# A GNN, attention and mixture-of-experts layer on one core: another order of steps between the second graph layer and the expert tiles

## The diff under test

**The sums.** ACT's copy is gone. ACT now makes the high part from the high half of the bank alone (`sums_high`: one activation from PSUM). DVE then makes the remainder of that (`sums_rest`, reads PSUM) and adds the low half (`sums_low`, reads PSUM too). The bank is free after `sums_low`. In layer 1 the two DVE steps of a group stand between hot tiles, one after each of two neighbouring tiles; `sums_rest` of the third group stands in the next chunk.

**The order.** From chunk 5 to the tiles the lists of all engines are rewritten. `router` is split (`router`, `router_shares`), so is `slot_places` (`count_members`, `slot_places`) and `second_layer` (`second_add`, `second_stats`). `gap_tanh` uses the Gelu table, so that two table loads are gone. Block 4's square root is replaced by a Newton iteration on DVE (`inverse_root`, 12 small instructions with the shift). Block 4's tokens are transposed ahead of the tiles, in one go, and its last two transposes go to `psC`; its `router` moves to iteration 0, `count_members` to 2, `slot_places` and the shares to 3, `table(2)` to 6; `table(1)` moves from iteration 2 to iteration -2. The three late `add_tokens` stand in iterations 14 and 15. SP loads `b2_rows` after two `xs` instead of before all.

```diff
-                act.copy(sum_place(nth, g)..., sum_parts(g)[:, :, 1, :]).then_inc(sums_out, 1)
-                act.wait_ge(sums_added, SG * nth + g + 1)
-                act.activation(sum_part(0, chunk, g), sum_place(nth, g), ACT.Copy, scale=1.0 / P).then_inc(sums_high_ok, 1)
+                act.activation(sum_part(0, chunk, g)..., sum_parts(g)[:, :, 0, :], ACT.Copy,
+                               scale=1.0 / P).then_inc(sums_high_ok, 1)
...
+            def sums_rest(chunk, nth, g):
+                if SG * nth + g >= 2:
+                    v.wait_ge(sums_low_ok, SG * nth + g - 1)
+                v.wait_ge(sums_high_ok, SG * nth + g + 1)
+                v.scalar_tensor_tensor(sum_place(nth, g)..., sum_parts(g)[:, :, 0, :], 1.0 / P,
+                                       sum_part(0, chunk, g)..., ALU.mult, ALU.subtract).then_inc(sums_rest_ok, 1)
             def sums_low(chunk, nth, g):
-                v.wait_ge(sums_high_ok, SG * nth + g + 1)
-                v.scalar_tensor_tensor(sum_part(1, chunk, g), sum_place(nth, g), 1.0 / P, sum_part(0, chunk, g),
-                                       ALU.mult, ALU.subtract).then_inc(sums_low_ok, 1)
+                v.wait_ge(sums_rest_ok, SG * nth + g + 1)
+                v.scalar_tensor_tensor(sum_part(1, chunk, g)..., sum_parts(g)[:, :, 1, :], 1.0 / P,
+                                       sum_place(nth, g)..., ALU.mult, ALU.add).then_inc(sums_low_ok, 1)
...
+            def inverse_root():
+                v.wait_ge(var_ok, C + 1)
+                st.did(v.tensor_scalar(half, var, -0.5, None, ALU.mult))
+                st.did(v.tensor_scalar(root.bitcast(I32), var.bitcast(I32), -0.5, float(0x5f3759df), ALU.mult, ALU.add))
+                for _ in range(3):
+                    st.wait()
+                    st.did(v.tensor_tensor(step, root, root, ALU.mult))
+                    st.wait()
+                    st.did(v.tensor_tensor(step, step, half, ALU.mult))
+                    st.wait()
+                    st.did(v.scalar_tensor_tensor(root, step, 1.5, root, ALU.add, ALU.mult))
...
             def add_sum(buf, order, i, nth):
-                    pe.wait_ge(sums_added, SG * (nth - 1) + g + 1)
+                    pe.wait_ge(sums_low_ok, SG * (nth - 1) + g + 1)
...
             def token_transposes(c):
+                if c == C - 2:
+                    pe.wait_ge(total_used, 1)
+                if c == C - 1:
+                    pe.wait_ge(second_ok, W * C)
```

More of the change, by code:

```diff
@@ L1135, in _ @@
             table(0)
-            sums_done(7, 2)
+            second_add(4)
+            second_stats(4)
+            token_scale(4)
+            router(3)
+            w2_low()
+            count_members(3)
+            router_shares(3)
+            slot_places(3)
             w1_low(1)
-            second_layer(4)
-            router(3)
-            token_scale(4)
-            slot_places(3)
             for t in range(-2, MOE_TILES):
@@ L1151, in _ @@
                 if t == -2:
-                    v.wait_ge(w_hi_ok, 3)
-                    v.tensor_tensor(w2_lo, w2_raw, w2_hi.bitcast(F32), ALU.subtract).then_inc(w_lo_ok, 1)
+                    total_read(1)
+                    table(1)
+                if t == 0:
+                    router(4)
                 if t >= 0:
@@ L1494, in _ @@
             ranks(1)
-            second_sums(7, 0, 2 * Q)
+            second_sums(7, 1 * Q, 2 * Q)
+            second_sums(7, 2 * Q, 3 * Q)
+            second_sums(7, 3 * Q, 4 * Q)
+            token_transposes(2)
+            second_sums(7, 4 * Q, 5 * Q)
+            logits(2)
             merge_transposed(3)
-            token_transposes(2, range(2 * W))
-            second_sums(7, 2 * Q, 3 * Q)
-            logits(2)
-            second_sums(7, 3 * Q, 4 * Q)
             ranks(2)
@@ L1550, in _ @@
                         m.then_inc(upped, 1)
+                if t == 1:
+                    ranks(4)
+                if t == 4:
+                    totals(2)
                 if t >= 0:
@@ L1658, in sums_high @@
             def sums_high(chunk, nth, g):
-                if SG * nth + g >= 2:
-                    act.wait_ge(sums_low_ok, SG * nth + g - 1)
                 act.wait_ge(summed, SG * nth + g + 1)
-                act.copy(sum_place(nth, g).rearrange("p (d f) -> p d f", f=HID), sum_parts(g)[:, :, 1, :]).then_inc(sums_out, 1)
-                act.wait_ge(sums_added, SG * nth + g + 1)
-                act.activation(sum_part(0, chunk, g), sum_place(nth, g), ACT.Copy, scale=1.0 / P).then_inc(sums_high_ok, 1)
+                act.activation(sum_part(0, chunk, g).rearrange("p (d f) -> p d f", f=HID), sum_parts(g)[:, :, 0, :], ACT.Copy,
+                               scale=1.0 / P).then_inc(sums_high_ok, 1)
             due = {UNITS // 2 - 1: 0, UNITS - 3: 1}
@@ L1725, in w1_high, with w2_high @@
                 act.copy(w1_split[:, 1, part], w1_raw[:, part]).then_inc(w_hi_ok, 1)
+            def w2_high():
+                act.wait_ge(in_w2, 16)
+                act.copy(w2_hi, w2_raw).then_inc(w_hi_ok, 1)
             act.preload_act_table(ACT.Sqrt)
+            second_high(5, 0)
             agg_copy(0)
-            second_high(5, 0)
+            second_high(5, 1)
             std(0)
+            second_high(5, 2)
             tokens(0)
-            second_high(5, 1)
-            second_high(5, 2)
             token_copies(0)
-            act.preload_act_table(ACT.Tanh)
+            second_high(6, 0)
+            agg_copy(1)
+            std(1)
+            act.preload_act_table(ACT.Gelu)
+            tokens(1)
             gap_tanh(0)
-            agg_copy(1)
-            act.preload_act_table(ACT.Sqrt)
-            second_high(6, 0)
-            std(1)
             second_high(6, 1)
-            tokens(1)
+            token_copies(1)
             agg_copy(2)
-            token_copies(1)
+            w1_high(0)
             second_high(6, 2)
-            act.preload_act_table(ACT.Tanh)
             gap_tanh(1)
@@ L1752, in _ @@
             std(2)
-            agg_copy(3)
+            act.preload_act_table(ACT.Gelu)
             tokens(2)
             token_copies(2)
-            w1_high(0)
-            act.preload_act_table(ACT.Tanh)
+            w1_high(1)
             gap_tanh(2)
+            act.preload_act_table(ACT.Sqrt)
+            agg_copy(3)
             second_high(7, 1)
-            act.preload_act_table(ACT.Sqrt)
+            second_high(7, 2)
             std(3)
+            act.preload_act_table(ACT.Gelu)
+            agg_copy(4)
             tokens(3)
-            second_high(7, 2)
-            w1_high(1)
-            agg_copy(4)
             token_copies(3)
-            std(4)
-            act.preload_act_table(ACT.Gelu)
+            w2_high()
+            tokens(4)
             gap_tanh(3)
-            tokens(4)
-            token_copies(4, LAST_TOKEN_PARTS[0:2])
-            act.wait_ge(in_w2, 16)
-            act.copy(w2_hi, w2_raw).then_inc(w_hi_ok, 1)
-            act.wait_ge(tok_transposed, C + 1)
-            token_copies(4, LAST_TOKEN_PARTS[2:3])
+            token_copies(4)
             act.wait_ge(router_ok, 2)
```

247 lines of the change are left out of this document (143 added, 104 removed).

## The computation

```python
xn = layernorm(x)                                     # 3125 nodes x 256
x  = x + gnn(xn, edges, W1, b1, W2, b2) + linear_attention(xn)
x  = x + moe(layernorm(x))                            # 8 experts, top 2
# gnn: two graph convolutions, 50000 edges (sorted by dst) + self loops
#   conv(h) = segment_sum((h @ W)[src] * norm, dst) + b
# moe: logits = tokens @ router_w.T ; the two best experts, softmax shares
#   out = tokens + sum_e combine[:, e] * (gelu(tokens @ w1[e] + b1[e]) @ w2[e] + b2[e])
```

## The kernel as it stood

| | us |
|---|---|
| three runs | 707.18, 708.41, 716.21 |
| median | 708.41 |
| the profiled execution | 709.75 |
| its span | 707.9 |
| PE busy | 568.2 (80%) |
| DVE busy | 500.1 (71%) |
| ACT busy | 357.9 (51%) |
| POOL busy | 135.8 (19%) |

### One profiled run, no edit

The page is one execution under the profiler, slowest core; times in us unless marked ns, Lnnn a source line. Parts: engine busy times, 40 slices in busy tenths (PEclk is TensorE's granted clock), DMA queues, the critical chain, the costliest instruction groups (busy, mean ns, idle before and its releaser), DMA issues.

```text
span 707.9 us, 13494 instructions
## 1 busy us (share of the span) xinstructions
PE 568.2 (80%) x4972; PEld 502.0 (71%) x4972; DVE 500.1 (71%) x1127; ACT 357.9 (51%) x648; POOL 135.8 (19%) x132
## 2 busy tenths in 40 slices
PE   0979983597999999999999999978667879999500
PEld 0235442477999999997899999967556779999500
DVE  6792988737999999995656654434753898888534
ACT  0024864468777777771211124144426758999300
POOL 2000000000000000000000000237437477666500
PEclk9999997689999999999999999999975999999855
DMA  7999999900423554100047675443453255554098
GB/s 184 245 284 283 283 282 282 321 0 2 200 118 150 233 234 175 60 1 2 1 161 305 260 317 208 171 153 95 135 173 105 76 171 174 159 153 135 15 253 289
DMA packets 80157, 121.16 MB, mean 171 GB/s; under 512 B 8573, under 2 KB 68770, under 8 KB 78429
## 3 DMA queue, kind: packets, MB, share of 16 engines
q1 hardware_dynamic: 70621, 107.03, 49.5%
q0 software_dynamic: 9472, 13.27, 5.8%
HBM read 50.00 MB, written 72.21 MB: 173 GB/s over the span
## 4 chain that ended last, share of the span: by engine, by line
PE 62%; DVE 21%; DMA 6%; ACT 6%; issue 3%; SPq 1%; POOL 0%; ACTq 0%; POOLq 0%; DVEq 0%
PE psB L1349 22%; DVE hot L731 7%; PE psB L1548 6%; PE psC L1570 4%; PE psC L1252 4%; DMA back<-expert_out 3%; PE psC L1349 3%; PE psA L1264 3%; PE psD L1264 3%; DMA acc<-in_x_dram 3%; PE psD L1411 2%; PE psD L1570 2%; PE psA L1531 2%; ACT counts L1603 1%; PE psD L1362 1%
## 5 line engine op out<-in xcount | busy, mean ns | idle before, releaser
L1349 PE MATMUL psB<-hs,counts 125*128 125x256 f16 x1600 | 211.0, 274 | 0.0
L1349 PEld LDWEIGHTS psB<-hs,counts 125*128 125x128 f16 x1600 | 172.6, 140 | 0.9
L731 DVE TENSOR_TENSOR hot<-iota_j,places 128x2048 bf16<-128x2048 bf16 x128 | 154.9, 1223 | 19.2 <-PE psA L1264 11.7
L614 POOL DMA_INDIRECT expert_slots<-rows,place x50 | 66.4, 1327 | 76.7 <-issue 44.0
L603 POOL IOTA row_of<- 128x25 f32 x1 | 0.2, 238 | 418.0 <-DVE acc L781 418.0
L1603 ACT CAST counts<-psA 128x1000 f16<-128x1000 f32 x64 | 63.3, 989 | 15.2 <-PE psA L1264 15.2
L1603 ACT CAST counts<-psD 128x1000 f16<-128x1000 f32 x64 | 63.6, 994 | 12.5 <-PE psD L1264 12.4
L1264 PE MATMUL psA<-hot 128*128 128x125 bf16 x512 | 49.5, 220 | 12.9 <-DVE hot L731 7.1
L1548 PE MATMUL psB<-xT_hi,w_now 128*128 128x256 f32 x256 | 49.9, 297 | 6.0 <-ACT w_now L1789 3.0
L1264 PEld LDWEIGHTS psA<-hot 128*128 128x128 bf16 x512 | 38.1, 98 | 22.8 <-DVE hot L731 12.4
L1349 PE MATMUL psC<-hs,counts 125*128 125x256 f16 x400 | 53.5, 275 | 0.0
(11 more groups left out here) (316 smaller groups left out, 1043.8 us busy)
## 6 DMA issues: line engine op xcount, KB each, us to landing
expert_slots<-zeros SPq DMA_DIRECT2D x8, 3536.0 KB, 30.1
kept_counts<-counts SPq DMA_DIRECT2D x6, 4000.0 KB, 12.6
counts<-kept_counts SPq DMA_DIRECT2D x6, 4000.0 KB, 12.6
xs<-expert_slots SPq DMA_DIRECT2D x32, 272.0 KB, 2.9
back<-expert_out SPq DMA_DIRECT2D x5, 1120.0 KB
w_raw<-in_L_ffn_w_dram SPq DMA_DIRECT2D x2, 2048.0 KB, 9.3
acc<-in_x_dram SPq DMA_DIRECT2D x1, 2800.0 KB
out_dram<-acc SPq DMA_DIRECT2D x5, 560.0 KB
```

What stands on the lines that cost most here:

```text
L614: pool.indirect_dma_start(slots[:, :], bass.IndirectOffsetOnAxis(place[0:PT, j, n:n + 1], 0), rows[0:PT, c, d, :], None).then_inc(spread[s ...
L731: v.tensor_tensor(hot[:, slot].rearrange("p g w n s -> p (g w) n s"), iota_j[:, :, :].unsqueeze(1).to_broadcast([P, 2 * pairs, P, PAIR]), ...
L1349: m = pe.matmul(sum_bank(g, d), counts5[0:PT, buf, a, d, :], hs2[0:PT, a, :, :].rearrange("p q f -> p (q f)"), start=first, stop=last, ski ...
```

## Timing with the edit

Run time went down by 3.9%.

Four runs of the changed kernel: 679.9 (the profiled one), 685.05, 688.22 and 690.74 us, median 686.63; beside them the kernel before had a median of 712.31 in four runs. The ratio is 0.961, interval 0.949 to 0.974; the run of 690.74 lies 1.6% above the fastest, counts as a slow one and is left out of the ratio. In a later series of runs it was 0.964 (0.958 to 0.970), median 685.24. The change makes the kernel faster by some 4%.

The account below looks back on a forecast made before the run. No engine was held full in the hole from chunk 5 to the tiles, where order decides; PE bounds layer 1. 4.3 + 0.3 + 11.8 + 3.0 + 1.0 = 20.4 us off 709.75 gave 689.3; range 680 to 700.

Parts of the forecast that it names:

- Term 1: Layer 1's sums: ACT's waits at chunk ends go, 0.6 us a chunk, -4.3 us for seven; last merge -0.3.
- the rival in which they stall PE: Layer 1: DVE's single steps between hot tiles stall PE, so the sums gain nothing or cost up to 8 us; 13%.
- Term 2: Chunks 5 to 7: the new order keeps PE fed, 68.3 us against 86.4, -18.1 us.
- Term 3: Serial part, chunk 7's end to first tile's transposes: gain given back, of the 18.1 us -11.8 are left.
- Term 4: From the first tile's transposes to the first down product: 11.5 us against 14.5, -3.0 us.
- Term 5: The tiles, first to last down product: table(1) leaves, router(4) and a third add_tokens enter; -1.0 us, between -3 and +3.
- the lower clock stays on in the tiles: Tiles run at PE's lower clock behind the serial part's gaps, some 3.1 us more each; 7 eat the gain; 4%.
- The spreads are late: POOL's spreads or w1, w2 land late, or DVE's lumps in the tiles are exposed: 3 to 8 us, 692 to 697; 18%.
- Everything packs: PE's clock stays up behind the serial part's 4 us gap and layer 1 gives its 6 us: 681; 12%.

Follow-up runs that it names:

- order_only: The changed kernel with the old four-step sums in both layers and two swaps on ScalarE (std(0), std(2) earlier); 705.45 us median, ratio 0.993.
- w2_low_later: The changed kernel with VectorE's w2_low behind count, shares, places and w1_low(1) instead of ahead of the count; 686.99 us in one run.
- combo_later: `combo` with VectorE's w2_low behind w1_low(1) instead of ahead of the count; 682.51 us median, ratio 0.960 of the kernel before.
- combo: The changed kernel with agg_copy(4) ahead of std(3) and the late add_tokens at the end of VectorE's loop; 681.23 us median, ratio 0.957 of before.

## Afterwards

### Why the prediction was right

The forecast was 689.3 for the profiled execution; the two profiled executions of the changed kernel were 679.9 and 687.25. By its terms, in the first and in the second profile:

*Term 1, layer 1's sums, -4.3 and -0.3.* Measured -3.9 and -5.5. The difference is the clock of the first chunk (0.94 and 1.00); like for like it is -5.5, so the term was a fifth too small. The chunk is 21.66 us (21.8 foreseen), and PE's wait for ACT's counts fell from the 5.3 us of the earlier trace rows to 2.0. DVE's single steps between the hot tiles cost nothing, so the rival in which they stall PE is out. The term has two of DVE's six steps a chunk read PSUM now; all six do, where three did before, and they take what they took: 0.42 us for two groups, 0.29 for the third.

*Term 2, chunks 5 to 7, -18.1.* Measured -19.5, with no PE wait over 0.8 us in the stretch. The size is right and **the reason was incomplete**. The prediction walked through the lists and took the order for the cause, and priced the sums in layer 1 alone. The runs show that the same order with the wait of the old sums loses 14 of these microseconds again (178.0 and 178.1 against 164.1), because each sum then holds ACT's whole list until DVE's list comes to its step. "After the change ACT does one activation there and waits for nobody" stands in term 1; it is what term 2 rests on as well, and the term does not say so. Read as written, with the order as the cause, it would promise the same for the order alone: theory A of `order_only` said 19 to 21 us, and 5.0 were measured.

*Term 3, the serial part, +6.3.* Measured +5.7 and +5.2. The hole ahead of `times_w2(4)` was to be over 4 us, and is 4.4, behind `std(3)` and the table load as described; the product ran at the lower clock (4.6 and 4.1 us, 4.3 foreseen); the transposes of block 4 waited 4.18 us for the count behind `w2_low`. For the price of a table switch the trace decides: the load began 0.02 us behind `std(3)`, took 1.28 us, and `agg_copy(4)` began 0.01 us behind it. The 2.66 us that the Trainium skill, "ScalarE: Activation LUTs", section "What ACT_TABLE_LOAD costs", counts for a switch were not paid here.

*Term 4, -3.0.* Measured -5.6 and -3.0. The difference is the 4.4 us for `logits(4)`: 2.4 us in the first profile, 4.2 in the second. The prediction took the lower clock for certain at this product; in the first profile it fell on `logits(3)` instead (3.65 us against 2.35). The terms as listed add up to 11.3 us and not 11.0; the 11.5 that the sum uses are not touched by it.

*Term 5, the tiles, -1.0.* Measured -1.6 and -1.1. The long intervals at `table(2)` (6.4 us) and at the three `add_tokens` (4.5 and 5.3) are there; the latter cost 3.2 us together, between the 2 and 4 named, and the `add_tokens` could have stood at the end for nothing.

*Not in the sum:* the stretch ahead of layer 1 and the end, -3.8 and -0.9 in the first profile, +0.2 and +1.3 in the second. They belong to no edit. With the clock in term 4 (2.7) and 0.6 in the tiles, less 1.6 of layer 1's first chunk and 0.5 of the serial part, they are the 7.4 us between the two profiles. That the first profile came out 9 us under the forecast is therefore for about half such luck, and the second, 2 us under it, is the fairer test.

Of the rivals, "the lower clock stays on in the tiles" is out: the mean there was 1.00 in both profiles, and between 0.97 and 1.00 in all others. "The spreads are late" did not come up in the times; but PE waited 0.8 us for the rows of tile 1 in `w2_low_later`, and 0.9 and 1.0 for those of tiles 0 and 1 in `combo_later`, so they land just there once the transposes come 3 us sooner. "Everything packs" describes the first profile in time (679.9), and in mechanism in part: `logits(4)` did run at the upper clock (2.4 us), but `times_w2(4)` (4.6) and block 4's transposes (1.90) did not, layer 1 gave 3.9 and not 6, and 4.7 us came from the stretch ahead of layer 1 and from the end.

### What to carry to other kernels

A wait in the middle of a small helper (copy, wait for the partner's add, round) is a lock on the engine's whole list, and its price is paid by whatever the list is to do next. Take such waits out first, and reorder afterwards: here each alone gave 1% or less, and both 4%. Before and after such a reordering, cut the traces at fixed marks and compare stretch by stretch, since executions of one program differ by more in stretches nobody touched than most single edits are worth. And a wait that is taken away uncovers what stands behind it: moving `w2_low` took the count's wait from 4.2 us to 0.8, but on top of the moved `agg_copy(4)` it gained nothing, because the rows of the first two tiles land no sooner.

### What was not expected of the hardware

- A tensor-tensor pass of 128x4096 on GpSimd took 8.82 us, twice VectorE's 4.42, and a VectorE instruction over 125x5 that started in it took 7.73 us instead of 0.15.
- The lower TensorE clock behind the gaps is not a constant of the program. The same `logits(4)` took 2.4 and 4.2 us in two executions. Where the 4.4 us hole ahead of it was closed, `times_w2(4)` ran at full speed (2.4 us instead of 4.6 and 4.1), and `logits(3)`, behind the next gaps (2.98 and 1.42 us), took 4.37 us; behind the same gap of 1.42 it took between 2.35 and 3.65 in the kernels with the hole. In layer 1 the first chunk, with the same 2.98 us gap in it, had a clock of 1.00 in three executions and of 0.94 in eleven. The Trainium skill, "TensorE: Matmul & The Clock Gate", section "What's actually happening", names the throttled level as the default that activity releases. That fits these rows, but none of them tells when it is granted.
- Left open: why this clock falls at one product in one execution and at another in the next, and why the load of one stored chunk came 1.3 us late in `combo` alone.
